# Attention scores on four quarters of TensorE's array, with one bank for each head, and two transposes of the first block moved from the DMA queue to TensorE

### What does this kernel compute?

```python
# layer norm, attention in chunks of 64 tokens, 16 heads of 64; x is (8, 2048, 1024)
x = x + 0.5 * ffn(layernorm(x))        # real and imaginary halves of 512, W_real and W_imag 512x512
# attention on layernorm(x):
attn = jnp.einsum('bhcqd,bhckd->bhcqk', q, k) * SCALE
attn = jnp.where(triu(ones(CS, CS), k=1), -65000.0, attn)
attn = jax.nn.softmax(attn, axis=-1)
out_local = jnp.einsum('bhcqk,bhckd->bhcqd', attn, v)
cum_k, cum_v = ...                     # running sums of the chunks' means, shifted by one chunk
cross = jax.nn.sigmoid(jnp.einsum('bhcsd,bhcd->bhcs', q, cum_k) * SCALE)
out = out_local + cross[..., None] * cum_v[:, :, :, None, :] * 0.5
x = x + out @ W_out
x = x + 0.5 * ffn(layernorm(x))
```

### Which lines change?

A unit's scores now use both row halves and both column halves of the array: the head hp picks the row half, as before, and chunk group g picks the column half, so that the 64x64 results of one head lie in one bank (PVt's two banks for even units, SS's two for odd ones, the first 256 columns of each). P and PT are laid out to match. Since unit 6 now occupies PVt, the gates wait for its exponentials and are issued behind the last v piece, with the order of ScalarE's instructions changed to match. In the first block only, P of units 6 and 7 is turned by TensorE, four 128x128 transposes each into a bank of the ring D behind the first feed-forward tile between the halves of pv, and ScalarE copies it to PT; these two transfers leave SyncE's queue.

```diff
+
+TURN_P = (6, 7)
...
     for _k, _t in [FFN_A[_b], FFN_B[_b]] + FFN_C[_b]:
         PIECES += [(_k, _t, w) for w in ("r", "i", "s")]
+        if (_k, _t) == FFN_C[0][0]:
+            PIECES += [("t", 0, _f) for _f in TURN_P]
     for _t in range(4 * _b, 4 * _b + 4):
...
-    if _d[0] in "qkv":
+    if _d[0] in "qkvt":
         _ev += 1
         EMPTIED[_d] = ("e", _ev)
...
+        def unit_ps(f):
+
+
+            return (PVt, SS)[f % 2][:].rearrange("p (h w) -> p h w", h=2)[:, :, 0:256]
+
+        def unit_rows(f):
+            return unit_ps(f).rearrange("p h (s k) -> p h s k", k=64)
+
+        def by_row(t):
+
+            return t.rearrange("p (h s) -> p h s", h=2)
+
+        def turned_ps(f):
+            return bank(("t", 0, f))[:, 0:256].bitcast(BF16).rearrange("p (i t) -> p i t", t=128)
+
+        def pt_count(f, b):
+
+            return 16 * (b + (f not in TURN_P))
...
             def scores(b, f):
...
-                so = f % 2 * 512
                 if u < 2:
 
-                    te.matmul(SS[:, so:so + 512].rearrange("p (c k) -> p c k", k=64), idn[:],
-                              maskneg.unsqueeze(1).broadcast_to((128, 8, 64)),
-                              start=True, stop=False, skip_group_check=True)
+                    for hp in range(2):
+                        te.matmul(unit_rows(f)[:, hp], idn[:],
+                                  maskneg.unsqueeze(1).broadcast_to((128, 4, 64)),
+                                  start=True, stop=False, skip_group_check=True)
                 else:
                     te.wait_ge(s_seed, u - 1)
-                for c in range(8):
-                    for hp in range(2):
-                        rows = slice(hp * 64, hp * 64 + 64)
-                        mm = te.matmul(SS[rows, so + c * 64:so + c * 64 + 64],
-                                       qT[rows, f, c * 64:c * 64 + 64],
-                                       kT[rows, f % 2, c * 64:c * 64 + 64],
-                                       start=False, stop=True, skip_group_check=True)
+                for s in range(4):
+                    for g in range(2):
+
+                        c = s // 2 * 4 + g * 2 + s % 2
+                        for hp in range(2):
+                            rows = slice(hp * 64, hp * 64 + 64)
+                            mm = te.matmul(unit_rows(f)[g * 64:g * 64 + 64, hp, s],
+                                           qT[rows, f, c * 64:c * 64 + 64],
+                                           kT[rows, f % 2, c * 64:c * 64 + 64],
+                                           start=False, stop=True, skip_group_check=True)
                 mm.then_inc(s_smm, 1)
 
             def gates(b):
                 te.wait_ge(s_glh, 4 * b + 4)
-                if b > 0:
-                    te.wait_ge(s_aev, 4 * b - 1)
+
+                te.wait_ge(s_exp, 8 * b + 7)
                 for f in (0, 2, 4, 6, 1, 3, 5, 7):
                     g = f // 2
                     mm = te.matmul(PVt[32 * g:32 * g + 32, 512:1024], glh[:, f, :],
@@ -463,8 +489,11 @@
                                       bd[r, fp * 128:fp * 128 + 128], tok[:, par],
...
                 for jj in (j, j + 1):
-                    te.wait_ge(s_pt[2 * jj], 16 * (b + 1))
-                    te.wait_ge(s_pt[2 * jj + 1], 16 * (b + 1))
+                    for f in (2 * jj, 2 * jj + 1):
+                        if b == 0 and f in TURN_P:
+                            te.wait_ge(s_ev, EMPTIED["t", 0, f][1])
+                        else:
+                            te.wait_ge(s_pt[f], pt_count(f, b))
...
@@ -475,7 +504,8 @@
                                 mm = te.matmul(
                                     (PVt, SS)[jj % 2][hp * 64:hp * 64 + 64, col:col + 64],
                                     v_sb[par * 64:par * 64 + 64, i4, d:d + 64],
-                                    PT[par * 64:par * 64 + 64, f, i4, hp * 64:hp * 64 + 64],
+                                    PT[par * 64:par * 64 + 64, f, hp * 2 + i4 // 2,
+                                       i4 % 2 * 64:i4 % 2 * 64 + 64],
                                     start=False, stop=True, skip_group_check=True)
                     mm.then_inc(s_pv, 1)
...
+            def turn_p(f):
+
+                empty_bank(("t", 0, f))
+                te.wait_ge(s_pn, f + 1)
+                for i in range(4):
+                    mm = te.transpose(turned_ps(f)[:, i, :], P[:, f % PBUF, i * 128:i * 128 + 128], idn[:])
+                mm.then_inc(s_piece, 1)
...
                 scores(b, 7)
                 v_piece(b, 6)
+                v_piece(b, 7)
                 gates(b)
-                v_piece(b, 7)
...
                 pv(b, 0)
                 for kind, t in FFN_C[b]:
                     ffn_tile(kind, t)
+                    if (kind, t) == FFN_C[0][0]:
+                        for f in TURN_P:
+                            turn_p(f)
                 pv(b, 2)
...
-                    sc.activation(P[:, u % PBUF, :], SS[:, f % 2 * 512:f % 2 * 512 + 512], AF.Exp,
-                                  scale=SCALE).then_inc(s_exp, 1)
+                        f0, b0 = (u - PBUF) % 8, (u - PBUF) // 8
+                        if b0 > 0 or f0 not in TURN_P:
+                            sc.wait_ge(s_pt[f0], pt_count(f0, b0))
+                    sc.activation(P[:, u % PBUF, :].rearrange("p (h w) -> p h w", h=2), unit_ps(f),
+                                  AF.Exp, scale=SCALE).then_inc(s_exp, 1)
 
                 def seed(f):
 
-                    sc.copy(SS[:, f % 2 * 512:f % 2 * 512 + 512].rearrange("p (c k) -> p c k", k=64),
-                            maskneg.unsqueeze(1).broadcast_to((128, 8, 64))).then_inc(s_seed, 1)
+                    sc.copy(unit_rows(f), maskneg.unsqueeze(1).unsqueeze(1).broadcast_to(
+                        (128, 2, 4, 64))).then_inc(s_seed, 1)
...
                 gate = PVt[:, 512:1024]
                 evict_v(6)
+                exp_unit(7)
+                evict_v(7)
                 sc.wait_ge(s_gate, b + 1)
                 a_step.up(sc.activation(gate, gate, AF.Relu, bias=gcl[:, 0:1]))
                 sc.wait_ge(a_step.sem, a_step.n)
                 a_step.up(sc.activation(gate, gate, AF.Exp, scale=-GS, bias=gcl[:, 1:2]))
-                exp_unit(7)
-                evict_v(7)
                 sc.wait_ge(a_step.sem, a_step.n)
                 a_step.up(sc.activation(gate, gate, AF.Ln, bias=1.0))
                 sc.wait_ge(a_step.sem, a_step.n)
...
                 evict_pv(0)
                 evict_pv(1)
+                if b == 0:
+                    for f in TURN_P:
+                        sc.wait_ge(s_piece, PIECE_AT["t", 0, f] + 1)
+                        sc.copy(PT[:, f], turned_ps(f)).then_inc(s_ev, 1)
                 for which, t in MID[b]:
                     normalise(which, t)
                 evict_pv(2)
...
                 def soft_sub(f):
                     u = 8 * b + f
-                    s3 = SS[:, f % 2 * 512:f % 2 * 512 + 512].rearrange("p (c k) -> p c k", k=64)
+                    s4 = unit_rows(f)
                     v.wait_ge(s_smm, u + 1)
                     if u >= 1:
 
                         v.wait_ge(s_sub, u)
-                    d_step.up(v.tensor_reduce(smx[:].unsqueeze(2), s3, axis=AX.X, op=MAX))
+                    d_step.up(v.tensor_reduce(by_row(smx[:]).unsqueeze(3), s4, axis=AX.X, op=MAX))
                     v.wait_ge(d_step.sem, d_step.n)
-                    v.tensor_tensor(s3, s3, smx[:].unsqueeze(2).broadcast_to((128, 8, 64)),
+                    v.tensor_tensor(s4, s4, by_row(smx[:]).unsqueeze(3).broadcast_to((128, 2, 4, 64)),
                                     SUB).then_inc(s_sub, 1)
...
-                turn_p(b, 6)
+                if b > 0 or 6 not in TURN_P:
+                    turn_p(b, 6)
                 for which, t in SIDE[b].get(7, []):
                     turn(which, t)
-                turn_p(b, 7)
+                if b > 0 or 7 not in TURN_P:
+                    turn_p(b, 7)
```

More of the change, by code:

```diff
@@ L679, in exp_unit @@
                     if u >= PBUF:
-                        sc.wait_ge(s_pt[(f - PBUF) % 8], 16 * (b + (f >= PBUF)))
-                    sc.activation(P[:, u % PBUF, :], SS[:, f % 2 * 512:f % 2 * 512 + 512], AF.Exp,
-                                  scale=SCALE).then_inc(s_exp, 1)
+                        f0, b0 = (u - PBUF) % 8, (u - PBUF) // 8
[3 more added lines that the diff above has]
+                                  AF.Exp, scale=SCALE).then_inc(s_exp, 1)
                 def seed(f):
-                    sc.copy(SS[:, f % 2 * 512:f % 2 * 512 + 512].rearrange("p (c k) -> p c k", k=64),
-                            maskneg.unsqueeze(1).broadcast_to((128, 8, 64))).then_inc(s_seed, 1)
+                    sc.copy(unit_rows(f), maskneg.unsqueeze(1).unsqueeze(1).broadcast_to(
+                        (128, 2, 4, 64))).then_inc(s_seed, 1)
                 def evict_v(f):
```

### What does the profiler show before the change?

The page is one execution under the profiler, slowest core; times in us unless marked ns, Lnnn a source line. Parts: engine busy times, 40 slices in busy tenths (PEclk is TensorE's granted clock), DMA queues, the critical chain, the costliest instruction groups (busy, mean ns, idle before and its releaser), DMA issues.

```text
span 376.4 us, 8536 instructions; the slowest of 8 cores (372.4 to 376.4 us)
## 1 busy us (share of the span) xinstructions
PE 351.9 (94%) x2790; PEld 168.1 (45%) x2790; DVE 245.7 (65%) x435; ACT 188.1 (50%) x369; POOL 206.6 (55%) x160
## 2 busy tenths in 40 slices
PE   4697899998699899999999999999999999999994
PEld 3454644444344344444544444444444444445442
DVE  4875587487656566467758684577456554685886
ACT  2885455553360265747810256657901667544450
POOL 2897069746179168694282047755390455840292
PEclk9699999999899999999999999999999999999998
DMA  7999999999835017342766022224164122324147
GB/s 206 304 171 150 149 140 168 121 170 180 154 57 103 9 34 124 76 95 43 144 146 212 7 44 56 44 57 79 37 141 167 30 46 42 71 44 169 30 80 283
DMA packets 79227, 41.23 MB, mean 110 GB/s; under 512 B 60368, under 2 KB 74960, under 8 KB 79184
## 3 DMA queue, kind: packets, MB, share of 16 engines
q1 hardware_dynamic: 63680, 28.98, 36.2%
q0 software_dynamic: 15504, 11.70, 22.2%
HBM read 26.16 MB, written 8.39 MB: 92 GB/s over the span
## 4 chain that ended last, share of the span: by engine, by line
PE 80%; DMA 5%; issue 5%; DVE 4%; POOL 3%; ACT 1%; DVEq 0%; POOLq 0%; ACTq 0%; SPq 0%
PE D L346 18%; PE D L379 14%; PE D L387 14%; PE D L398 13%; PE D L368 11%; DMA PT<-P 4%; PE SS L416 3%; POOL stage L982 2%; PE D L502 2%; PE PVt L462 1%; PE SS L490 1%; DMA lnf<-stage 1%; DMA ln2t<-gab_in 1%; DVE x_sb L796 1%; PE SS L475 1%
## 5 line engine op out<-in xcount | busy, mean ns | idle before, releaser
L987 POOL TENSOR_TENSOR x_sb<-x_sb,bias_sb 128x1024 f32<-128x1024 f32 x32 | 75.2, 2352 | 21.4 <-ACT stage L644 17.8
L982 POOL TENSOR_SCALAR stage<-x_sb,negm,rstd 128x1024 bf16<-128x1024 f32 x42 | 50.2, 1197 | 58.6 <-ACT rstd L623 58.2
L1002 POOL TENSOR_TENSOR P<-P,smr 128x512 bf16<-128x512 bf16 x32 | 33.4, 1043 | 73.6 <-DVE smr L879 73.6
L398 PE MATMUL D<-wv,ln2t 128*128 128x512 bf16 x256 | 60.6, 379 | 0.0
L368 PE MATMUL D<-wo,qT 128*128 128x512 bf16 x256 | 57.5, 386 | 0.3
L387 PE MATMUL D<-ln2t,wqk 128*128 128x512 bf16 x240 | 57.0, 380 | 0.0
L379 PE MATMUL D<-ln2t,wqk 128*128 128x512 bf16 x240 | 56.7, 379 | 0.0
L888 DVE TENSOR_REDUCE smx<-SS 128x8 f32<-128x512 f32 x32 | 22.1, 691 | 44.1 <-PE SS L416 43.9
L702 ACT CAST qT<-D 128x512 bf16<-128x512 f32 x32 | 18.5, 578 | 57.7 <-PE D L379 53.0
L368 PEld LDWEIGHTS D<-wo,qT 128*128 128x128 bf16 x256 | 25.1, 99 | 31.2 <-issue 2.6
L709 ACT CAST kT<-D 128x512 bf16<-128x512 f32 x32 | 18.8, 586 | 39.4 <-PE D L387 38.0
(11 more groups left out here) (108 smaller groups left out, 467.5 us busy)
## 6 DMA issues: line engine op xcount, KB each, us to landing
y_out<-x_sb SPq DMA_DIRECT2D x16, 512.0 KB, 2.8
x_sb<-x_in SPq DMA_DIRECT2D x10, 512.0 KB, 9.3
wqk<-w_qk POOLq DMA_DIRECT2D x4, 1024.0 KB, 18.9
x_sb<-x_in POOLq DMA_DIRECT2D x6, 512.0 KB, 9.5
wv<-w_v POOLq DMA_DIRECT2D x2, 1024.0 KB, 21.1
wo<-w_out POOLq DMA_DIRECT2D x4, 512.0 KB, 21.6
bias_sb<-bias_in SPq DMA_DIRECT2D x1, 512.0 KB, 7.3
PT<-P SPq DMA_TRANSPOSE x32, 2.5
```

The source lines that it names most:

```text
L398: mm = te.matmul(bank(d), ln2t[:, i, i4 * 128:i4 * 128 + 128], wv[:, i, half * 512:half * 512 + 512], start=i == 0, stop=i == 7)
L982: g.tensor_scalar(stage[:, k % 3, :], xs(t), negm[:, m:m + 1], rstd[:, m:m + 1], ADD, MULT).then_inc(s_n[which], 1)
L987: g.tensor_tensor(xs(t), xs(t), bias_sb[:], ADD).then_inc(s_b1 if which == "n1" else s_b3, 1)
L1002: g.tensor_tensor(p3, p3, smr[:, u % 2].unsqueeze(2).broadcast_to((128, 8, 64)), MULT).then_inc(s_pn, 1)
```

### What were the times without the change?

| | before |
|---|---|
| median of 3 runs | 378.61 us (377.96 to 381.86) |
| profiled execution, its own time | 377.9 us |
| span of its slowest core | 376.4 us |
| cores' spans | 372.4 to 376.4 us |
| PE busy | 351.9 us (94%) |
| DVE busy | 245.7 us (65%) |
| ACT busy | 188.1 us (50%) |
| POOL busy | 206.6 us (55%) |
| L416 scores on PE | 512 matmuls, 14.0 us busy |

### What was expected?

TensorE was taken to bound the projection stages; 4.9 us (three blocks' scores), 0 to 1.6 (first block's), 1.9 (transposes) and 0.5 (gates) summed to 7.3 to 8.9 us less. Taking 7.3 gave 371.3 us, range 368.0 to 375.2.

### What happened to the run time?

The kernel now needs 0.79% less time.

The changed kernel takes 376.61 us (median of 20 runs, against 378.78 us for 20 runs of the kernel before). The ratio is 0.9921 with a 95% interval of 0.9898 to 0.9944, so 3.0 us less (2.1 to 3.9). It is taken from the means without the few runs in which the cores of one die ran at a lower clock, and so is not the quotient of the two medians. The forecast of 371.3 us, with a range down to 368.0 and up to 375.2, was too low.

What follows compares the result with a forecast made beforehand.

Steps and rivals of the forecast that it cites:

- booked as a gain of 1.9 us: First block, P 6 and 7 turned on TensorE: net gain forecast at 1.5 to 2.3 us, entered in the sum as 1.9.
- booked as 4.9 us for three blocks: Scores in three of the four blocks: 4.9 us less; the first block's scores were entered separately as 0 to 1.6 us.
- the second wait in the first block: First block: TensorE's wait of 2.82 us for P 7's transfer, after one of 1.41 us; claimed to go.
- 0.5 us and up to 0.8 us of ring waits: First block: eight 128-column transposes cost 0.5 us; the bank ring may wait up to 0.8 us for VectorE's adds.
- scores' gain of 0.2 us a unit: Scores, sixteen matmuls a unit: about 0.17 us on four quarters against 0.38 us; 0.2 us less, 32 times, 6.5 us.
- their 1.6 us: First block's scores: gain of 1.6 us that may be swallowed where the first wait ends with a transfer in a loaded queue.
- Perhaps 0.5 us: Gates behind the last v piece: they lose their wait of 0.35 us for glh; two such waits, perhaps 0.5 us.
- The risk that later gate activations would hold up P times V: Gate activations start some 2 us later, taken as covered by feed-forward tiles; otherwise P times V waits about 1 us a block.
- strongest way to the other side: Scores gain nothing, later gates delay P times V about 1 us a block, ring waits eat the rest: about 380 us.

### Why was the prediction wrong?

The prediction named the right side, faster, and the right pace-setter, TensorE in the projection stages, but it forecast 7.3 us where 3.0 us (2.1 to 3.9) were measured. **The main cause of the measured outcome: the scores on four quarters and the new order of the gates save 4.8 us, and the two transposes give 1.6 us of it back.** Without the transposes the kernel ran at 0.9874 (0.9846 to 0.9902) of the kernel before; with the transposes alone at 1.0043 (1.0021 to 1.0065). The product, 0.9917, agrees with the 0.9921 (0.9898 to 0.9944) of the whole. So the largest miss is the transposes, booked as a gain of 1.9 us, and the next is the scores, booked as 4.9 us for three blocks where all four gave some 3.7 us.

1. **The step that failed first: the second wait in the first block "goes", for a net gain of 1.5 to 2.3 us. It had the wrong sign.** The prediction saw TensorE wait 2.82 us there and took the wait for a part of the kernel's time. The wait, for P 7's transfer, stood in the profile of the slowest core and in no other core's; the other seven had no wait there. So on most cores the change took nothing away and added its own cost: eight transposes with a wait of 0.50 us for VectorE to empty a bank of the ring, 1.12 us on TensorE. With the transposes alone, scores and gates left as they were, the first block up to its output projection, on the core where it was shortest, grew from 52.77 to 54.01 us, and the kernel took 1.6 us more (0.8 to 2.5). The cost was forecast about right (0.5 us and up to 0.8 us of ring waits); the gain was not there.

2. **Even the core that had the wait could not have given much.** The time is that of the slowest core. That core's span was 376.4 us, but three others without the wait took 375.7, 375.8 and 375.9 us, so with those cores as they were the time of that execution could have fallen by some 0.5 us at most. On the core itself part of the wait was covered: it reached the output projection 4.5 us later than the shortest of the others and then lost 1.6 us in it (15.57 us instead of 13.97 us). There the granted clock was 0.57 from 101 to 105 us, after the wait of 2.82 us (0.50 is the lower of the two levels, 1.2 GHz). Of these 6.1 us some 2.7 us were left at the end of the block, which took 82.09 us from its first undivided q piece to the next block's first, against 79.26 and 79.44 us on the two cores with the fewest waits and 80.97, 81.51 and 81.59 us on three that had other waits. All five had, ahead of the block's last feed-forward tile, a wait of 3.2 to 3.3 us for lnf, which on the late core was 1.43 us, and half the clock just behind it. The two remaining cores kept the full clock there: 77.98 and 78.39 us. The wait for lnf ends a chain of ScalarE, GpSimd and a transfer behind pv. These are readings of the traces; no run took the lnf wait away.

3. **The scores' gain of 0.2 us a unit was mis-sized: it is 0.12 us.** The prediction halved the 0.33 us that 32 matmuls of P times V took until more matmuls of the same kind, and set the 0.17 us for sixteen against the 0.38 us from a unit's first score to the next piece. So it scaled a part that does not shrink, and its price came from a row with another neighbour: up to a full-array piece 32 of them took 0.40 us in the changed kernel. A unit's scores took 0.25 us after the change. With every score issued twice on four quarters, 32 matmuls took 0.37 us until the next piece, and 16 took 0.25 us; so a round of four matmuls, one on each quarter, costs 0.03 us, and some 0.125 us remains with none. Before the change, eight rounds of two: 8 x 0.031 + 0.125 = 0.37 us. After it, four rounds of four: 0.25 us. Over 32 units that is 3.8 to 4.0 us, not 6.5 us. The fixed part is seen directly in the start times of single matmuls: before, after and with the scores twice, a unit's last score starts 0.125 us before the full-array piece, while within P times V the first matmul of a next group starts 0.07 us after the last of the one before. The separate banks of the two heads are not what gains: in one bank, before the change, the two matmuls of a round already started 3 ns apart. The Trainium skill, "TensorEngine Tiling (Array Packing)", Key Properties, says that changing the tiling mode drains TensorE; the trace agrees so far as the step from 64x64 quarters to the full array takes longer, 0.125 us against 0.07 us. That a drain fills this time, no run shows.

4. **The first block's scores were not swallowed.** The prediction thought that a wait for a transfer might swallow their 1.6 us and booked nothing for them. Without the transposes the first block up to its output projection, on the core where it was shortest, fell from 52.77 to 51.96 us: seven units of 0.12 us, since the first unit's scores run ahead of this stretch.

5. **The gates were under-sized.** "Perhaps 0.5 us" was forecast for two waits for glh, the input of the gates; their new order alone gave 1.0 us by the traces and 1.6 us (0.9 to 2.2) timed. The risk that later gate activations would hold up P times V did not come about.

By the traces of PE up to the output projections, then: 4.7 us are gained without the transposes. Of these 1.0 us belong to the gates' order, by the run with it alone, and the other 3.7 us to the scores; 31 units of 0.12 us are 3.7 us too. Less the 1.2 us that the transposes cost by themselves, 3.4 us should be left. The traces of the whole change show 3.5 us, and the timing 3.0 us (2.1 to 3.9).

The prediction's strongest way to the other side, about 380 us, asked that the scores gain nothing on four quarters (they gained 0.12 us a unit), that the later gates make P times V wait (no such wait appeared) and that waits in the ring of banks eat the rest. The last is real but small (0.50 us).

### What carries over to other kernels?

Before a wait goes into the sum, look for it on the other cores of the same profile: the page shows the slowest core, and when that wait is gone, the next core is the slowest. When quarter-array work sits between full-array pieces, split its time into rounds and a fixed passage, and scale only the rounds; a price taken from a row is good for the same neighbour only. When a change has two parts that act in different places, sum them separately, and time each alone. Here one part would have been better left out: without the transposes the kernel took 374.31 us, with them 376.61 us.

### What was not expected of the hardware?

Quarters that work side by side cost almost nothing beside each other: a round of two 64x64 matmuls and a round of four both took 0.03 us (0.37 to 0.38 us for 16 in twos and for 32 in fours, each up to the next piece). The Trainium skill, "TensorEngine Tiling (Array Packing)", Key Properties, says that different tiles can load weights and multiply in parallel; the trace agrees, with 32 matmuls on four quarters against 16 on two in the same time.

The granted clock fell by half behind some of TensorE's longer waits, and where it fell moved with them. In the changed kernel's slowest core (columns start:end, length, busy of PE, PEld, DVE, ACT, POOL, clock, DMA):

```profile
120.00:123.20 3.20, 0.85 (x4) 0.20 (x2) 2.69 (x5) 0.00 (x0) 3.04 (x2) 1.00 0.73 140
123.40:126.60 3.20, 2.50 (x6) 0.89 (x7) 0.00 (x0) 0.00 (x0) 1.15 (x1) 0.50 0.00 0
127.00:130.00 3.00, 3.00 (x16) 1.36 (x14) 2.46 (x3) 0.04 (x1) 0.00 (x0) 1.00 0.00 0
```

PE was busy 0.85 of 3.20 us, then had half the clock (1.2 GHz), then the full one. The tile behind the wait took 4.03 us on the chain; on the kernel before's core 4, where the wait was 1.43 us and the clock stayed full, it took 2.75 us. Two cores of this profile (4 and 7) kept the full clock behind the same wait of 3.2 us, and their spans, 370.6 and 370.7 us, are the shortest. In the kernel before it was the same: cores 1 and 6 kept it behind a wait of 3.2 us and were the shortest, 372.5 and 372.4 us, the others 375.3 to 376.4 us. What decides between the cores, no run here shows.
